# Zero-padded queries per head, no four-row tile in layer 1, and other places for weight loads

## What was changed

Queries are stored once per head in a buffer of eight blocks: an even head in rows 0 to 63, an odd one in rows 64 to 127, with zeros in the other half. So the score product takes all 128 rows of the key buffer, which holds two heads, and the zeros remove the other head. The last addition of the rotation and the multiplication by the norm are each two operations on 64 partitions for queries. The halves meet at row 2304 and not 2308; layer 1 then has neither the four-row tile nor the group of 128 keys, and the first tiles have one key block of 128 less. Casts of W1, loads of the fold weights and the first five W1 loads stand at other steps. Small buffers are packed in one, and some scratch shares the probability buffer.

```diff
-HALF0 = 2308
+HALF0 = 2304
+NT0 = 19
...
-KVG += [KvGroup(1, 384, 128, 4, 0)]
 KVG += [KvGroup(1, 512 + GW * g, GW, GW, 4) for g in range(NG)]
-KV0 = [2, 9]
+KV0 = [2, 8]
 
 TILES = []
 for _l in range(2):
-    TILES.append(AttTile(_l, 0, U0, 4, 384, 1, 0, 5, 0))
+    if _l == 0:
+        TILES.append(AttTile(_l, 0, U0, 4, 384, 1, 0, 5, 0))
     for _i in range(18):
         _q = 512 + 128 * _i
-        _k = _q - 512 if _l == 0 else max(384, _q - 512)
+        _k = _q - 512 if _l == 0 else max(512, _q - 512)
...
-        if i in (5, 12, 19):
-            o.put("w1c", l=0, i=i // 7)
+        if i in (4, 9, 14, 19):
+            o.put("w1c", l=0, i=i // 5)
...
-            if j % 2 == 1 and 4 * (g - 1) + j // 2 < 5:
-                q = 4 * (g - 1) + j // 2
-                out = out + [("w1c", dict(l=0, i=3 + q, v=QK0[g] + j + 1))]
+            if j == 5:
+                out = out + [("w1c", dict(l=0, i=3 + g, v=QK0[g] + j + 1))]
...
+        if f < 0 and k in (3, 20):
+            out.append(("w1c", dict(l=0, i=6 + k // 20, j0=HEADS * units[k][0] + units[k][1])))
+        if f < 0 and k >= 20 and k % 2 == 0 and (k - 20) // 2 < RW1:
+            out.append(("w1l", dict(l=0, i=(k - 20) // 2)))
...
-    for n in range(RW1):
-        o.put("w1l", l=0, i=n)
...
-                    if i in (2, 9, 16, 23):
-                        w = (2, 9, 16, 23).index(i)
+                    if i in (2, 12, 29, 31):
+                        w = (2, 12, 29, 31).index(i)
...
-                    if l == 0 and i >= 3:
+                    if l == 0 and i in (4, 5):
                         gp.wait_ge(s_kd, s.v)
-                    if l == 1:
+                    if l == 1 or i >= 6:
...
-                    ro = 64 * (h % 2)
                     if h == 0:
                         t.wait_ge(free_t, BY["kn", QK0[KV0[X.l] + X.g + 1] - 1].t + 1)
                     turn_a(t, s)
-                    q0 = 388 * (h // 2) + (X.qc if X.m == 128 else 0)
+                    q0 = 388 * h + (X.qc if X.m == 128 else 0)
                     for p, kc, w in key_pieces(X):
                         kc += RING * (h // 2)
-                        t.matmul(ps[0:X.m, p:p + w], qb[ro:ro + 64, q0:q0 + X.m], kr[ro:ro + 64, kc:kc + w],
-                                 start=(p % 512 == 0), stop=False, tile_position=(ro, 0))
+                        t.matmul(ps[0:X.m, p:p + w], qz[:, q0:q0 + X.m], kr[:, kc:kc + w],
+                                 start=(p % 512 == 0), stop=False)
...
-            qc = 388 * s.i + (G.qc if G.qn == GW else 0)
-            return qb[:, qc:qc + G.qn]
+            qc = 776 * s.i + (G.qc if G.qn == GW else 0)
+            return qz[0:64, qc:qc + G.qn], qz[64:128, qc + 388:qc + 388 + G.qn]
...
+                    if n == 0:
+                        v.memset(qz, 0.0)
+                    A, Bt = kq_home(s) if s.h else qt[n % 2][:, 0:w], t2[n % 2][:, 0:w]
                     v.wait_ge(free_a[J.a % 2], J.a // 2 + 1)
                     v.tensor_tensor(out=A, in0=raw[n % 2][:, 0:w], in1=rt[:, c0:c0 + w], op=OP.mult)
                     v.wait_ge(full_v, s.v + 1)
                     v.tensor_tensor(out=Bt, in0=pv[:, 0:w], in1=rt[:, s0:s0 + w], op=OP.mult).then_inc(free_v, 1)
                     v.drain()
-                    v.tensor_tensor(out=A, in0=A, in1=Bt, op=OP.add).then_inc(s_kd, 1)
+                    if s.h:
+                        v.tensor_tensor(out=A, in0=A, in1=Bt, op=OP.add).then_inc(s_kd, 1)
+                    else:
+                        even, odd = kq_home(s)
+                        v.tensor_tensor(out=even, in0=A[0:64, :], in1=Bt[0:64, :], op=OP.add)
+                        v.tensor_tensor(out=odd, in0=A[64:128, :], in1=Bt[64:128, :], op=OP.add).then_inc(s_kd, 1)
...
-                        v.tensor_tensor(out=home, in0=pv[:, 0:w], in1=home, op=OP.mult).then_inc(free_v, 1)
+                        bank, free = pv, free_v
                     else:
                         v.wait_ge(full_t, s.t + 1)
-                        v.tensor_tensor(out=home, in0=ptf[:, 0:w], in1=home, op=OP.mult).then_inc(free_t, 1)
+                        bank, free = ptf, free_t
+                    if s.h:
+                        v.tensor_tensor(out=home, in0=bank[:, 0:w], in1=home, op=OP.mult).then_inc(free, 1)
+                    else:
+                        even, odd = home
+                        v.tensor_tensor(out=even, in0=bank[0:64, 0:w], in1=even, op=OP.mult)
+                        v.tensor_tensor(out=odd, in0=bank[64:128, 0:w], in1=odd, op=OP.mult).then_inc(free, 1)
                 elif k == "S":
                     X = TILES[i]
                     m, w = X.m, 128 * X.nk
...
+                    if m == 4:
+                        v.wait_ge(s_ovz, 1)
+                        v.tensor_scalar(out=on[0:m, :], in0=on[0:m, :], scalar1=zm[0:m, :], scalar2=None,
+                                        op0=OP.mult).then_inc(free_v, 1)
```

More of the change, by code:

```diff
@@ L39 @@
 OTW = 392
-T0 = (-508, 1280)
+T0 = (-512, 1280)
 def kcol(u):
@@ L219, in kv_groups_of @@
 def kv_groups_of(f):
-    return [0, 1, 2] if f == 0 else [8, 9] if f == 6 else [f + 2] if f < 6 else [f + 3]
+    return [0, 1, 2] if f == 0 else [f + 2]
 def first_kv(i):
@@ L459, in v_last @@
     return [max(a for a in of if a % 2 == q) // 2 + 1 for q in range(2)]
-NU0 = HEADS * (NT // 2)
+NU0 = HEADS * NT0
 def pr_no(u):
@@ L572, in _prep_core @@
     zc = np.ones((128, 1), np.float32)
-    zc[U0 - 1 - 384, 0] = float(s)
+    zc[U0 - 1 - 384:, 0] = float(s)
     d = {
@@ L583, in _prep_core @@
         "zero": np.zeros((128, 512), np.float32),
-        "zerob": np.zeros((128, 8, 125), bfloat16),
+        "zerob": np.zeros((128, 8, 1), bfloat16),
         "wk": np.ascontiguousarray(np.asarray(inp["L0_attn_Wk"]).reshape(8, 128, DIM).transpose(1, 0, 2)),
@@ L634, in build_program @@
     zero_d = din("zero", [128, 512])
-    zerob_d = din("zerob", [128, 8, 125], BF16)
+    zerob_d = din("zerob", [128, 8, 1], BF16)
     fw_d = [din(nm, [128, 8, DIM]) for nm in ("wk", "wv", "wqT", "wout")]
@@ L646, in build_program @@
     b2_d = [din(f"b2_{l}", [1, DIM]) for l in range(2)]
-    out_d = nc.dram_tensor("out", [NOWN, DIM], F32, kind="ExternalOutput").ap()
+    out_d = nc.dram_tensor("out", [NOWN - 4, DIM], F32, kind="ExternalOutput").ap()
     def dsp(name, shape, dt=F32):
@@ L672, in build_program @@
         minit = sbt("minit", [4, 128], BF16)
[L673 to L676, removed]
-        lgb = [sbt(f"lgbb{l}", [128, 16], F32) for l in range(2)]
[L678 to L683, removed]
+        small = sbt("small", [128, 192], F32)
+        zc, tiny, eps, phc, zm = (small[0:4 if i == 4 else 128, i:i + 1] for i in range(5))
+        qk = [small[:, 5 + 2 * l:7 + 2 * l] for l in range(2)]
+        b1 = [small[:, 9 + 44 * l:53 + 44 * l] for l in range(2)]
+        sta, bst, ng, mus = small[:, 97:113], small[:, 113:125], small[:, 125:153], small[:, 153:191]
+        lgb = [sbt(f"lgbb{l}", [128, 16], F32) for l in range(2)]
         wqkv = sbt("wqkvb", [128, 12288], BF16)
@@ L720, in build_program @@
         vr = sbt("vring", [128, 9 * 512], BF16)
-        qb = sbt("qb", [128, 4 * 388], BF16)
+        qz = sbt("qz", [128, 8 * 388], BF16)
         rot0 = sbt("rotb", [128, 4 * GW], BF16)
         xTb0 = sbt("xTb", [128, 8 * GW], BF16)
-        sq = [sbt(f"sq{i}", [128, GW], BF16) for i in range(2)]
         raw = [sbt(f"raw{i}", [128, GW], BF16) for i in range(2)]
@@ L727, in build_program @@
         pbuf = [prs[:, 640 * i:640 * i + 640] for i in range(2 * NB1)]
-        na, nb, nx, ny = (prs.bitcast(F32)[0:48, GW * i:GW * i + GW] for i in range(4))
-        rhl = prs[0:48, 8 * GW:9 * GW]
-        t2 = [prs[:, GW * i:GW * i + GW] for i in (9, 10)]
+        na, nx, ny = (prs.bitcast(F32)[0:48, GW * i:GW * i + GW] for i in range(3))
+        rhl = prs[0:48, 6 * GW:7 * GW]
+        t2, qt, sq = ([prs[:, GW * i:GW * i + GW] for i in (q, q + 1)] for q in (7, 9, 11))
         ms = sbt("ms", [128, NJ * 388], BF16)
@@ L734, in build_program @@
         w2s = sbt("w2s", [128, NJ * DIM], BF16)
-        ng = sbt("ng", [128, 28], F32)
         oT = sbt("oT", [128, 4 * OTW], BF16)
@@ L769, in build_program @@
         s_xfs = [sem(f"xf_out{i}") for i in range(NXR)]
-        s_sg, s_mu0 = sem("o_sigma"), sem("mini_sigma")
+        s_sg, s_ovz = sem("o_sigma"), sem("mini_edge")
         s_arow = sem("bias_row")
@@ L810, in turn_a @@
                 t.wait_ge(s_hTa, half_act[s.a - 2] + 1)
-        N_C0, N_C1 = 2, 17
+        N_C0, N_C1 = 2, 18
         def mask_of(tile, p, w):
@@ L829, in sync_program @@
                       (spread.rearrange("p (j r) -> p j r", j=8), spread_d), (swapm, swap_d), (maskt, masks_d),
-                      (minit, mini_d), (zc, zc_d), (qk[0], qk_d[0]), (qk[1], qk_d[1]), (lgb[0], lgb_d[0]),
+                      (minit, mini_d), (zc, zc_d), (zm, zc_d[124:128, :]), (qk[0], qk_d[0]), (qk[1], qk_d[1]), (lgb[0], lgb_d[0]),
```

(67 more changed lines are left out.)

## What the kernel has to compute

```python
# x: (4, 4096, 1024)
x = x + attention_over_64_row_summaries(layernorm(x))      # 16 heads of 64, once
x = x + ffn_block(layernorm(x))                            # the part below

def ffn_block(x):                                          # dim 1024, 8 heads of 64
    for l in range(2):                                     # two layers
        h = shift_token(x)                                 # upper half of columns from row t-1
        q, k, v = split(h @ wqkv[l])
        q, k = rotary(l2norm(q) * qs), rotary(l2norm(k) * ks)
        x = x + local_attention(q, k, v) @ wo[l]           # own window of 512 and the one before
        h = layernorm(shift_token(x))                      # 0 <= t_query - t_key <= 512
        a, g = split(h @ w1[l] + b1[l])                    # 2 x 2730
        x = x + (a * gelu(g)) @ w2[l] + b2[l]
    return x
```

## Where the time went without the edit

| | |
|---|---|
| median time | 2382.15 us |
| profiled execution, its own time | 2397.79 us |
| its span, slowest core | 2396.2 us |
| cores | 2360.9 to 2396.2 us, clock 0.918 to 0.939 |
| TensorE busy | 2093.3 us (87%) |
| VectorE busy | 1250.0 us (52%) |
| ScalarE busy | 864.4 us (36%) |
| DMA | 373.42 MB, 156 GB/s |
| chain: TensorE, VectorE, DMA, issue | 67%, 9%, 9%, 5% |
| W1 products (L1345) | 722.0 us |
| W2 products (L1358) | 459.8 us |
| score products (L1265), all forms | 135.5 us, 656 of them |
| chain at 354.21 and 405.41 us: loads of projection inputs | 27.97 and 23.44 us |
| chain at 462.56 us: DMA issuer, L914 | 27.88 us |
| chain at 499.32 us: load of the first residual tile | 6.24 us |

### Its profile

One profiled execution on the slowest core, in us unless ns is written; L12 is line 12 of the kernel. 1 busy time (PEld: TensorE's weight loads), 2 busy tenths in 40 slices (PEclk: granted clock), 3 DMA queues, 4 the chain that ended last, 5 costly groups with the idle time before them and its releaser, 6 DMA issues.

```text
span 2396.2 us, 42553 instructions; the slowest of 8 cores (2360.9 to 2396.2 us)
## 1 busy us (share of the span) xinstructions
PE 2093.3 (87%) x13344; PEld 1059.4 (44%) x13344; DVE 1250.0 (52%) x2253; ACT 864.4 (36%) x1830; POOL 384.0 (16%) x444
## 2 busy tenths in 40 slices
PE   3359995668999989999899798899998999989987
PEld 1134442234545545545455443354453544535443
DVE  5559994544455455554555524554545545464531
ACT  3223453234254343543434322433423333242420
POOL 0022330000020120110201100203213031121203
PEclk7569997657999999999999877899999999999999
DMA  9956788983585795837448653478568484765753
GB/s 231 201 132 127 142 129 139 110 176 86 178 151 127 198 150 159 167 98 212 112 155 173 118 157 100 116 238 191 137 210 166 128 225 113 227 140 183 168 152 110
DMA packets 213806, 373.42 MB, mean 156 GB/s; under 512 B 111194, under 2 KB 131290, under 8 KB 211480
## 3 DMA queue, kind: packets, MB, share of 16 engines
q1 hardware_dynamic: 191736, 261.55, 40.5%
q0 software_dynamic: 21856, 109.16, 25.9%
HBM read 342.20 MB, written 86.86 MB: 179 GB/s over the span
## 4 chain that ended last, share of the span: by engine, by line
PE 67%; DVE 9%; DMA 9%; issue 5%; DVEq 4%; ACT 3%; SPq 2%; ACTq 0%; POOL 0%; POOLq 0%
PE pg L1345 29%; PE pg L1358 10%; PE pa L1218 5%; DMA wqkvb<-xs 4%; PE pa L1265 3%; PE pa L1313 3%; PE pa L1253 2%; DMA xTb<-xT_sp 2%; PE pa L1268 2%; DMA pr<-pr 2%; PE pa L1180 2%; DVE ng L1696 2%; DVEq L1542 2%; PE pt L1277 1%; PE pg L1197 1%
## 5 line engine op out<-in xcount | busy, mean ns | idle before, releaser
L1345 PE MATMUL pg<-hT,w1r 128*128 128x384 bf16 (+1 forms) x4224 | 722.0, 330 | 0.3
L1345 PEld LDWEIGHTS pg<-hT,w1r 128*128 128x128 bf16 x4224 | 411.9, 99 | 292.0 <-issue 23.0
L1358 PE MATMUL pg<-w2s,ms 128*128 128x512 bf16 (+1 forms) x1672 | 459.8, 387 | 5.7 <-DVE ms L1777 5.7
L1777 DVE SCALAR_TENSOR_TENSOR ms<-pg,b1b,gl 128x384 bf16<-128x384 f32 (+1 forms) x264 | 163.2, 618 | 434.7 <-PE pg L1345 434.6
L1478 ACT ACTIVATE pr<-pa,ng 128x640 bf16<-128x640 f32 (+4 forms) x304 | 229.5, 755 | 427.3 <-DVE ng L1696 399.2
L1696 DVE TENSOR_REDUCE ng<-pa 128x1 f32<-128x640 f32 (+4 forms) x304 | 233.5, 772 | 185.8 <-PE pa L1268 183.4
L1508 ACT ACTIVATE gl<-pg,b1b 128x384 bf16<-128x384 f32 (+1 forms) x264 | 153.6, 582 | 487.4 <-PE pg L1345 487.2
L1071 POOL TENSOR_TENSOR rs<-rs,b2b 128x512 f32<-128x512 f32 (+1 forms) x76 | 96.6, 1274 | 533.0 <-DMA rs<-mid_sp 527.3
L1358 PEld LDWEIGHTS pg<-w2s,ms 128*128 128x128 bf16 (+1 forms) x1672 | 133.0, 98 | 82.0 <-issue 14.4
L1265 PE MATMUL pa<-kring,qb 64*128 64x128 bf16 (+4 forms) x656 | 135.5, 295 | 24.0 <-ACT pr L1478 21.2
L1218 PE MATMUL pa<-xTb,wqkvb 128*128 128x384 bf16 (+2 forms) x864 | 151.8, 321 | 2.2 <-DVE xin L1735 1.8
(11 more groups left out here) (165 smaller groups left out, 2456.1 us busy)
## 6 DMA issues: line engine op xcount, KB each, us to landing
w1r<-w1b_sp SPq DMA_DIRECT2D x264, 512.0 KB, 4.0
w1b_sp<-w POOLq DMA_DIRECT2D x14, 1536.0 KB, 20.6
mid_sp<-xin POOLq DMA_DIRECT2D x72, 256.0 KB, 4.4
rs<-mid_sp SPq DMA_DIRECT2D x72, 256.0 KB
wqkvb<-xs SPq DMA_DIRECT2D x32, 512.0 KB, 17.2
x2r<-xs SPq DMA_DIRECT2D x22, 512.0 KB, 6.8
xf_sp<-x2r POOLq DMA_DIRECT2D x18, 512.0 KB, 11.7
xTb<-xT_sp SPq DMA_DIRECT2D x24, 384.0 KB, 6.7
```

Source lines behind the costliest of these rows:

```text
L1345: mm = t.matmul(pg[:, 512 * q:512 * q + w], w1r[n % RW1][:, 1024 * q + 128 * c:1024 * q + 128 * c + 128], hT[:, 388 * c + c0:388 * c + c0 ...
L1358: mm = t.matmul(pg[0:X.m, 512 * hf:512 * hf + 512], ms[:, 388 * j + q0:388 * j + q0 + X.m], w2s[:, DIM * j + 512 * hf:DIM * j + 512 * hf + ...
L1777: v.scalar_tensor_tensor(out=ms[:, c0:c0 + w], in0=pg[:, 512:512 + w], scalar=b1[l][:, NJ + i:NJ + i + 1], in1=gl[n % 2][:, 0:w], op0=OP.a ...
```

## Expected

TensorE was taken to set the pace where the change acts most often. Gains of 45 + 11 + 22 + 12 + 8 = 98 us, against 4 us for VectorE, gave 2288 us, range 2250 to 2330.

## Timing with the edit

Faster: a run takes 4.2% less time than it did.

The changed kernel took 2279.68 us (median of 4 runs, 2269.34 to 2290.19), where the kernel before took 2379.23 and 2382.15 us, and 2280.79 us in a second measurement on another occasion. As a ratio to the kernel before it is 0.9576 (95% interval 0.9497 to 0.9654) and 0.9589 (0.9551 to 0.9626): about 100 us, or 4.1 to 4.2%, faster.

The account below looks back on a forecast made before the run.

Parts of the forecast that it names:

- the window of 1448 to 1570 us: Stage at granted clock 0.81: 24 score units for 32, shorter key lists and no small projection group save about 22 us.
- The tile: Layer 1 loses its four-row tile; its W2 products, half of 22.4 us, save 11 us in a packed stage.
- The seams: Gaps around 64-row score matmuls between W2 products, about 0.20 us per head and tile; full height closes both, 45 us.
- the ceiling of 59 us: Most that closing both gaps in 296 remaining units could give; cut to 45 us because TensorE waits anyway in some.
- The W1 loads: At the start, five loads ahead of the first residual tile hold the DMA issuer 27.9 us; moving them gives 12 us.
- The fold weights: Two of four 4 MB loads come after the row statistics, so the fold overlaps them: 8 us.
- VectorE's: Split query additions and multiplications add some 40 us of work, mostly under half-idle W1 stages: 4 us lost on the path.

## Review

### Why the total was right and its terms were not

**The main cause of the measured gain is the turn between the two layers.** With the halves put back at 2308 alone, so that layer 1 has its group of 128 keys and its tile of 4 rows again, the kernel took 2338.8 us against 2280 to 2281 us with the whole change in place: 58 of some 100 us, or 45 by the ratios to the kernel before that ran beside each. Without the computation of the group of 128 keys, but with the tile and the longer key lists, it took 2305.9 us on the same occasion. So the group is worth 33 us and the rest 26 (11 to 15 by the ratios).

**What the group did** was not foreseen, and this is the first step that failed. It shared one W1 stage, the last of layer 0, with the group of 384 columns. The small group's steps took the free places around the end of the W2 stage before. With one group, 56 of the large group's 88 projection products run in that W2 stage; with two, all 88 stood between the W1 products, and the norms did not fit in: the last W1 product ended at 1423.7 us and the first W2 product came at 1439.7, with VectorE at the norms in between. The stage took 98.9 us with both groups and 68.7 us with one. Some 17 us of the difference are TensorE's own work (busy 84.7 us in the stage for 67.9), the rest is idle time. The forecast named the small group in its estimate for the next W2 stage and gave it nothing in the W1 stage. It took the window of 1448 to 1570 us for that W2 stage, put 22 us on it, and did not see that the first 31 us of that window belonged to a W1 stage that had begun at 1366 us and took 112 us where each other one of the layer takes 69. A comparison of the stages by length would have shown it at once.

**The tile** was taken rightly in kind. The forecast had 11 us for its W2 products and 22 us for the stage of its scores. Measured, that stage fell from 89.3 us to 73.0 us and the next one, which has the tile's W2 products, from 79.1 to 74.2: the W2 products, 11 us of TensorE work, gave 5 us, and the scores' stage gave 16. TensorE also waits in that stage; that this is why the products gave less is likely, but no run shows it alone.

**The seams**, the gaps of 0.10 us on either side of a score product on 64 rows, were read rightly and priced too high, 45 us for 25. With the scores alone put back on 64 rows the kernel took 2305.6 us and both gaps were back, on the same zeros, so the height alone makes them. The W2 stages grew by 23.5 us in sum, as the mean of eight cores; the ratios to the kernel before would give 12 to 15. Layer 0 paid for most of it, 15 us in five stages; the six stages of layer 1 together paid 6. One of these took 75.2 us either way on the slowest core, while TensorE was busy 3 us less of it without the seams: it already waited for transposes and rows there, and over the whole kernel the wait for transposed probabilities was 19.3 us with 64 rows and 20.8 and 22.6 us in two profiles without. The step that failed is the discount from the ceiling of 59 us to 45: it took TensorE as the pace-setter in nearly every W2 stage from a few packed microseconds near 1660 us, where the granted clock was 1.00 and nothing waited. The Trainium skill, "TensorE: Matmul & The Clock Gate", section "The mechanism", says that a weight load is pulled ahead of running products when its row group doesn't conflict or when it goes to the background buffer. The trace agrees so far as it shows: in the changed kernel a full-height score load starts at 1545.08 us, 0.22 us ahead of its product and while others run, and in the kernel before a 64-row one starts together with its product at 1656.63 us, after 0.44 us without a load.

**The W1 loads** were worth nothing, not 12 us. The chain of waits before had 27.9 us of the DMA issuer behind them. With casts and loads of W1 put back alone that wait returned (32.0 us) and the time stayed at 2280.8 us. A residual tile's load of 37 to 43 us behind the W2 loads was the next thing to wait for, in both. The step that failed took a piece of the chain for a price.

**The fold weights**, of which two of four loads moved behind the row statistics, were worth about 20 to 25 us by the times and the start of W1 (14 to 17 by the ratio), not 8. With their loads alone put back, the statistics ended at 132.5 us and not 107.8, and the first W1 product came at 576.0 us and not 554.4. The step that failed counted only an overlap of the fold with the loads. It missed that the statistics waited for their own rows behind those loads: in the chain before, one load of rows took 17 to 28 us at a time. The outer attention behind them took 182 to 189 us on every core, with the loads early and late, so what the statistics gained stayed gained.

**VectorE's** added work, 20 to 25 us net, cost next to nothing, as forecast: the full W1 stages stayed at 68 to 69 us. With the halves where they were before it is 47.5 us (1297.5 for 1250.0), for which the forecast had 40. No run took these split operations out alone, nor the packed small buffers and the shared scratch.

The parts sum to 58 + 25 + 23 + 0 = 106 us by times of different occasions, against about 100 measured; by the ratios they are 45 + 13 + 16 + 0 = 74, and some 25 us would lie in parts that were not put back alone or in the parts acting together. The turn between the layers is the largest part either way. The forecast of 98 us, 94 after 4 for VectorE, met the total by luck, because its terms missed in both directions: by the first sum, 20 too much for the seams and 12 for the W1 loads, 25 too little for the turn and 15 for the fold.

### What to carry to other kernels

Cut the trace into the kernel's own repeated stages and list their lengths before pricing a change; one stage that differs from its sisters (112 us among 69) held more here than the gaps of all W2 stages together. A wait in the chain tells who came last, not what its removal gives: look for what would come next at the same place. A gap of TensorE counts in full only in stages where it waits for nothing else: of 59 us of gaps some 25 counted here.

### What the runs showed of the hardware

A product on 64 of the 128 rows opened a gap of 0.10 us before and another behind it, at full clock, also where the 64 rows beside it held zeros; a full-height product with twice the rows and half of them zeros left no gap (0.21 us from its start to the next product for 512 columns, 0.32 on 64 rows).

In the profile of the kernel before, six of eight cores, on both dies, ran the last W1 stage of layer 0 at a granted clock of 0.76 to 0.81 (1366 to 1466 us), between the two levels of 1.2 and 2.4 GHz, with TensorE busy in 96.6 of 100 us on the slowest core; 16 products of 384 columns took 3.15 us there and 2.60 at a clock of 1.00. In the 26 us ahead of it TensorE of that core had been busy 15.9 us, at a mean clock of 0.80. That does not tell the cores apart: cores 0 and 4 had both been busy 20.1 of these 26 us, and core 0 stayed low while core 4 came back. Cores 4 and 5 were at 0.91 to 1.00 from 1360 to 1440 us and ended some 25 us earlier (2360.9 and 2365.6 us). In the profile with the halves put back at 2308 the same stage ran at 0.96 to 1.00 between 1360 and 1400 us on all cores. The Trainium skill, "TensorE: Matmul & The Clock Gate", section "Seeing it yourself", describes a third state of 13/16 of the clock, 1.95 GHz, for a whole die once three of its cores run dense products, held while the load lasts. 384 columns in 3.15/16 us are 1.95 GHz, so the level agrees; the rest does not in this execution, since all cores ran dense W1 stages of 69 us at 1.00 before and after this one, and cores 4 and 5 left the state while 6 and 7 of their die stayed in it. What sets it off here stays open. What it costs can be read within this execution: the W1 stage took 98.1 and 98.4 us on cores 4 and 5 and 108.7 to 113.9 on the other six, and the W2 stage behind it 87.3 and 88.8 against 90.6 to 93.9, so 10 to 16 us and some 2 to 7 us. This execution took 2397.79 us, 15 us more than the two times of the kernel before given above, so little of the 100 us between those times and the changed kernel's is likely owed to it; no trace of such a run was kept.
